# Maxima, reciprocals and copies of two attention heads in one instruction each, over two adjacent PSUM banks

### What is the reference?

```python
def _L0_attn_ref(resid, W_Q, W_K, W_V, W_out, b_out):      # 16 heads of 64, 8 key/value groups
    ...
    scores = jnp.einsum('bqgre,bkge->bgrqk', q, k) / jnp.sqrt(jnp.float32(D_HEAD))
    scores = jnp.where(causal_mask, jnp.float32(-1000000.0), scores)
    probs = jax.nn.softmax(scores, axis=-1)
    z = jnp.einsum('bgrqk,bkge->bqgre', probs, v)
    ...
def _L0_xattn_ref(x, context, Wq, Wk, Wv, Wout, bout):     # 8 heads of 64, context 512 x 192
    ...
    sim = jnp.einsum('bihd,bjhd->bhij', q, k) * SCALE
    attn = jax.nn.softmax(sim, axis=-1)
    out = jnp.einsum('bhij,bjhd->bihd', attn, v).reshape(b, n, HEADS * DIM_HEAD)
    return out @ Wout + bout

x = _layernorm(x + _L0_attn_ref(x, ...), axis=-1)          # stage 0
x = _layernorm(x + _L0_xattn_ref(x, ctx_768, ...), axis=-1)  # stage 1
...                                                        # stages 2 to 5
```

### Which lines change?

For a pair of units there is now one reduction over two adjacent score banks (128 x 2 x keys), one reciprocal of two sums, and one copy of both transposed blocks. VectorE takes the copies of every second pair and ScalarE those of the others, where before each took one head of every pair. The maxima wait for both scores, the reciprocals for both exponentials, and the first transposes of a pair for both engines' earlier copies. To make banks adjacent, all eight are one tensor; the other stages use slices of it. Exponentials, GpSimd's scaling and all of TensorE's work stay one instruction (or group) per unit.

```diff
--- before.py
+++ after.py
@@ -329,12 +329,12 @@
             copy_z(j // (QT * A.group))
 
 
-def pool_attention(nc, pool, A, b, norm_row=None, keys=unit_keys):
+def pool_attention(nc, pool, A, b, norm_row=None, keys=unit_keys, together=1):
     U = QT * A.heads
     for u in range(U):
         nk = keys(A, u) * P
         pr = A.probs[:, u % P_SLOTS, 0:nk]
-        pool.wait_ge(A.rinv_ready, at(b, U, u + 1))
+        pool.wait_ge(A.rinv_ready, at(b, U // together, u // together + 1))
         apart(pool, A.passed["pool"])
         nc.gpsimd.tensor_scalar(pr, pr, A.rinv[:, u:u + 1], 1.0, ALU.mult, ALU.mult).then_inc(A.probs_ready, 1)
         if norm_row is not None and u == 5:
@@ -378,14 +378,16 @@
         pe.wait_ge(A.probs_ready, at(b, U, u + 1))
         if u < 2:
             pe.wait_ge(A.y_added, at(b, QT, 0))
-        pe.wait_ge(A.probsT_copied[u % 2], at(b, U // 2, u // 2))
+        if u % 2 == 0:
+            for e in range(2):
+                pe.wait_ge(A.probsT_copied[e], at(b, U // 4, (u // 2 + 1 - e) // 2))
         for k in range(pair_keys(A, u)):
             last = nc.tensor.transpose(A.TB[u % 2][:, k * P:(k + 1) * P], A.probs[:, u % P_SLOTS, k * P:(k + 1) * P], A.ident)
         last.then_inc(A.probsT_ready, 1)
 
     def values(pair):
         for e in range(2):
-            pe.wait_ge(A.probsT_copied[e], at(b, U // 2, QT * (pair + 1)))
+            pe.wait_ge(A.probsT_copied[e], at(b, U // 4, QT // 2 * (pair + 1)))
         pe.wait_ge(A.z_copied, at(b, A.heads // 2, pair - 1))
         for k in range(QT):
             c0 = k * P if A.causal else 0
@@ -405,16 +407,16 @@
             values((i - PAIR_VALUES_LAG) // (2 * QT))
 
 
-def pair_copy(nc, eng, A, b, u):
-
-    U = QT * A.heads
-    pair, qt, j = pair_unit(u)
-    n = pair_keys(A, u)
-    eng.wait_ge(A.probsT_ready, at(b, U, u + 1))
+def pair_copy(nc, eng, A, b, w):
+
+    W = QT * A.heads // 2
+    pair, qt, _ = pair_unit(2 * w)
+    n = pair_keys(A, 2 * w)
+    eng.wait_ge(A.probsT_ready, at(b, 2 * W, 2 * w + 2))
     eng.wait_ge(A.values_done, at(b, A.heads // 2, pair - 1))
-    out = A.probsT[:, pair % 2, j, 0:n, qt * P:(qt + 1) * P]
-    in_ = A.TB[u % 2][:, 0:n * P].rearrange("p (k q) -> p k q", k=n)
-    if j == 0:
+    out = A.probsT[:, pair % 2, :, 0:n, qt * P:(qt + 1) * P]
+    in_ = A.TB_pair[:, :, 0:n * P].rearrange("p j (k q) -> p j k q", k=n)
+    if w % 2 == 0:
         nc.scalar.activation(out, in_, ACT.Copy).then_inc(A.probsT_copied[0], 1)
     else:
         nc.vector.tensor_copy(out, in_).then_inc(A.probsT_copied[1], 1)
@@ -425,48 +427,50 @@
 
     def exps(u):
         nk = pair_keys(A, u) * P
-        act.wait_ge(A.negmax_ready, at(b, U, u + 1))
+        act.wait_ge(A.negmax_ready, at(b, U // 2, u // 2 + 1))
         act.wait_ge(A.probsT_ready, at(b, U, u - P_SLOTS + 1))
         nc.scalar.activation(A.probs[:, u % P_SLOTS, 0:nk], A.S[u % PAIR_BANKS][:, 0:nk], ACT.Exp,
                              bias=A.negmax[:, u:u + 1], accum_out=A.sums[:, u:u + 1]).then_inc(A.exp_done, 1)
 
-    for i in range(U + PAIR_LAG):
-        v = i - PAIR_LAG
-        if v >= 0 and v % 2 == 0:
-            pair_copy(nc, act, A, b, v)
+    for i in range(0, U + PAIR_LAG, 2):
+        w = (i - PAIR_LAG) // 2
+        if w >= 0 and w % 2 == 0:
+            pair_copy(nc, act, A, b, w)
         if i < U:
             exps(i)
+            exps(i + 1)
 
 
 def dve_pair_attention(nc, dve, A, b, norm_row=None):
     U = QT * A.heads
 
-    def negmax(u):
-        nk = pair_keys(A, u) * P
-        dve.wait_ge(A.scores_ready, at(b, U, u + 1))
-        nc.vector.tensor_reduce(A.negmax[:, u:u + 1], A.S[u % PAIR_BANKS][:, 0:nk], AX, ALU.max, negate=True).then_inc(A.negmax_ready, 1)
-
-    def rinv(u):
-        dve.wait_ge(A.exp_done, at(b, U, u + 1))
-        nc.vector.reciprocal(A.rinv[:, u:u + 1], A.sums[:, u:u + 1]).then_inc(A.rinv_ready, 1)
+    def negmax(w):
+
+        nk = pair_keys(A, 2 * w) * P
+        dve.wait_ge(A.scores_ready, at(b, U, 2 * w + 2))
+        nc.vector.tensor_reduce(A.negmax[:, 2 * w:2 * w + 2], A.S_pairs[w % 2][:, :, 0:nk], AX, ALU.max, negate=True).then_inc(A.negmax_ready, 1)
+
+    def rinv(w):
+        dve.wait_ge(A.exp_done, at(b, U, 2 * w + 2))
+        nc.vector.reciprocal(A.rinv[:, 2 * w:2 * w + 2], A.sums[:, 2 * w:2 * w + 2]).then_inc(A.rinv_ready, 1)
 
     def copy_z(pair):
         dve.wait_ge(A.values_done, at(b, A.heads // 2, pair + 1))
         nc.vector.tensor_copy(A.zT[:, pair, :], A.Z[pair % 2]).then_inc(A.z_copied, 1)
 
-    for i in range(U + PAIR_VALUES_LAG + 2):
-        if norm_row is not None and i == 4:
+    for w in range((U + PAIR_VALUES_LAG) // 2 + 1):
+        if norm_row is not None and w == 2:
             dve_moments(nc, dve, A, norm_row)
-        if norm_row is not None and i == 10:
+        if norm_row is not None and w == 5:
             dve_result(nc, dve, A, norm_row)
-        if i < U:
-            negmax(i)
-        if 1 <= i <= U:
-            rinv(i - 1)
-        v = i - PAIR_LAG
-        if 0 <= v < U and v % 2 == 1:
+        if w < U // 2:
+            negmax(w)
+        if 1 <= w <= U // 2:
+            rinv(w - 1)
+        v = w - PAIR_LAG // 2
+        if 0 <= v < U // 2 and v % 2 == 1:
             pair_copy(nc, dve, A, b, v)
-        v = i - PAIR_VALUES_LAG - 2
+        v = 2 * w - PAIR_VALUES_LAG - 2
         if v >= 0 and v % (2 * QT) == 0:
             copy_z(v // (2 * QT))
... 
@@ -490,7 +494,8 @@
-        banks = [psum(f"bank{i}") for i in range(8)]
+        all_banks = root.enter_context(nc.psum_tensor("banks", [P, 8, T], F32))
+        banks = [all_banks[:, i, :] for i in range(8)]
...
@@ -652,7 +657,8 @@
-                L.S, L.TB, L.Z = [banks[i][:] for i in range(PAIR_BANKS)], [banks[4][:], banks[5][:]], [banks[6][:], banks[7][:]]
+                L.S, L.TB, L.Z = [banks[i] for i in range(PAIR_BANKS)], [banks[4], banks[5]], [banks[6], banks[7]]
+                L.S_pairs, L.TB_pair = [all_banks[:, 0:2, :], all_banks[:, 2:4, :]], all_banks[:, 4:6, :]
...
@@ -760,9 +766,9 @@
-                        pool_attention(nc, pool, L, 0, keys=pair_keys)
+                        pool_attention(nc, pool, L, 0, keys=pair_keys, together=2)
                         with nc.Fori(0, NB - 1, engines=[ET.Pool]) as b:
-                            pool_attention(nc, pool, L, b + 1, norm_row=b, keys=pair_keys)
+                            pool_attention(nc, pool, L, b + 1, norm_row=b, keys=pair_keys, together=2)
```

More of the change, by code:

```diff
@@ L608, in common @@
             L.bias, L.per = bias, per
-            L.tokens, L.residual, L.h, L.result, L.xT, L.J = tokens[:], residual[:], hbuf[:], result[:], xT[:], [banks[6][:], banks[7][:]]
+            L.tokens, L.residual, L.h, L.result, L.xT, L.J = tokens[:], residual[:], hbuf[:], result[:], xT[:], [banks[6], banks[7]]
             L.ident, L.ident_bf, L.future, L.minus_half, L.consts_loaded = ident, ident_bf, future, minus_half, consts_loaded
@@ L630, in attention_of @@
             L.z_bias, L.z_part, L.heads, L.group, L.z_step, L.z_rows, L.causal = None, z_step * group, heads, group, z_step, z_rows, causal
-            L.S, L.TB, L.Z = [banks[i][:] for i in range(S_BANKS)], [banks[3][:], banks[4][:]], banks[5][:]
+            L.S, L.TB, L.Z = [banks[i] for i in range(S_BANKS)], [banks[3], banks[4]], banks[5]
             L.probs, L.probsT = take(P_SLOTS, T), take(2, QT, T)
@@ L797, in narrow_cross_attention @@
                 L.ctx_in = lambda b: a["ctxT"][bass.ds(b, 1)].rearrange("o (k p) t -> p (o k) t", p=96)
-                ST, S, Z, J = [banks[0][:], banks[1][:]], [banks[i][:] for i in range(2, 5)], banks[5][:], [banks[6][:], banks[7][:]]
+                ST, S, Z, J = [banks[0], banks[1]], [banks[i] for i in range(2, 5)], banks[5], [banks[6], banks[7]]
                 stT_ready, exp_done, s_ready, max_done = sem("stT_ready"), sem("exp_done"), sem("s_ready"), sem("max_done")
@@ L1463, in gated_experts @@
                 peak, total, inverse = take(QT), take(QT), take(QT)
-                Y, G, WB = ([banks[3 * i + j][:] for i in range(2)] for j in range(3))
+                Y, G, WB = ([banks[3 * i + j] for i in range(2)] for j in range(3))
                 route_step, shifted_ready, exps_ready, gates_ready = sem("route_step"), sem("shifted_ready"), sem("exps_ready"), sem("gates_ready")
@@ L1730, in project @@
                                 for n, (xa, wa) in enumerate(parts):
-                                    last = nc.tensor.matmul(banks[m % RING][:], xa, wa, start=(n == 0), stop=(n == len(parts) - 1))
+                                    last = nc.tensor.matmul(banks[m % RING], xa, wa, start=(n == 0), stop=(n == len(parts) - 1))
                                 last.then_inc(moe_ready, 1)
@@ L1882, in project @@
                                 part = product[m // 2 % 3][:, 8 * half:8 * half + 8, :]
-                                nc.vector.tensor_tensor(part, banks[m % RING][:].rearrange("p (e d) -> p e d", e=8),
```

(3 more changed lines are left out.)

### What does the profiler show before the change?

The page is one execution under the profiler, slowest core; times in us unless marked ns, Lnnn a source line. Parts: engine busy times, 40 slices in busy tenths (PEclk is TensorE's granted clock), DMA queues, the critical chain, the costliest instruction groups (busy, mean ns, idle before and its releaser), DMA issues. The chain is left out here.

```text
span 4956.6 us, 75110 instructions
## 1 busy us (share of the span) xinstructions
PE 4303.2 (87%) x20452; PEld 2628.1 (53%) x20452; DVE 2625.3 (53%) x7652; ACT 1921.4 (39%) x5069; POOL 1180.2 (24%) x2226
## 2 busy tenths in 40 slices
PE   7888888889889977888868888888789999799998
PEld 4555555544444445666645555555433333387877
DVE  4444444445455465545546666666566666343333
ACT  4333433334334331111136666666445555311111
POOL 2222222223223232323323334343300000000000
PEclk9999999999999988988989999999889999799999
DMA  1000000010000010000010000000244443100000
GB/s 59 13 13 13 13 13 13 9 55 20 16 24 24 16 45 13 13 25 13 16 38 14 13 13 14 14 14 9 100 107 115 110 107 83 31 13 25 13 25 13
DMA packets 121866, 160.62 MB, mean 32 GB/s; under 512 B 14132, under 2 KB 88628, under 8 KB 120628
## 3 DMA queue, kind: packets, MB, share of 16 engines
q1 hardware_dynamic: 121656, 158.52, 11.1%
HBM read 107.04 MB, written 50.86 MB: 32 GB/s over the span
## 5 line engine op out<-in xcount | busy, mean ns | idle before, releaser
L339 POOL TENSOR_SCALAR arena<-arena 128x512 f32<-128x512 f32 (+3 forms) x800 | 464.6, 583 | 1326.3 <-DVE arena L451 1262.1
L430 ACT ACTIVATE arena<-bank,arena 128x512 f32<-128x512 f32 (+3 forms) x768 | 439.6, 578 | 285.4 <-DVE arena L447 281.7
L447 DVE TENSOR_REDUCE arena<-bank 128x1 f32<-128x512 f32 (+3 forms) x768 | 415.3, 546 | 227.7 <-PE bank L374 138.5
L383 PE MATMUL bank<-consts,arena 128*128 128x128 f32 x2304 | 391.8, 290 | 134.7 <-DVE arena L420 99.8
L1308 DVE TENSOR_REDUCE arena<-bank 128x1 f32<-128x512 f32 x512 | 339.5, 687 | 208.6 <-PE bank L1081 203.8
L151 ACT ACTIVATE arena<-bank 128x512 f32<-128x512 f32 (+2 forms) x192 | 107.8, 562 | 840.1 <-PE bank L121 389.5
L383 PEld LDWEIGHTS bank<-consts,arena 128*128 128x128 f32 x2304 | 250.4, 143 | 304.1 <-POOL arena L339 164.2
L1235 ACT ACTIVATE arena<-bank 128x512 f32<-128x512 f32 x512 | 295.7, 597 | 289.4 <-PE bank L1092 275.4
L222 POOL TENSOR_TENSOR small<-small,consts 128x4 f32<-128x4 f32 x48 | 49.0, 1021 | 1459.2 <-DVE small L202 1459.2
L370 PE MATMUL bank<-arena 64*128 64x512 f32 (+3 forms) x1536 | 360.9, 536 | 9.5 <-ACT arena L430 7.6
L1497 PE MATMUL bank<-experts_parts 128*128 128x512 f32 x1440 | 350.8, 394 | 15.0 <-DVE experts_parts L1619 14.4
(11 more groups left out here) (244 smaller groups left out, 8121.3 us busy)
## 6 DMA issues: line engine op xcount, KB each, us to landing
tokens_after<-result SPq DMA_DIRECT2D x40, 512.0 KB, 3.2
tokens<-tokens_after SPq DMA_DIRECT2D x40, 512.0 KB, 4.1
residual<-tokens_after SPq DMA_DIRECT2D x40, 512.0 KB, 3.9
l1x_q_rows<-arena_parts SPq DMA_DIRECT2D x24, 512.0 KB, 3.8
l1x_k_rows<-arena_parts SPq DMA_DIRECT2D x24, 512.0 KB, 3.8
arena_parts<-l1x_q_rows SPq DMA_DIRECT2D x64, 192.0 KB, 4.6
arena_parts<-l1x_k_rows SPq DMA_DIRECT2D x64, 192.0 KB, 5.0
tokens<-in_x_dram SPq DMA_DIRECT2D x8, 512.0 KB, 4.2
```

Of the source, the lines that this page charges most:

```text
L339: nc.gpsimd.tensor_scalar(pr, pr, A.rinv[:, u:u + 1], 1.0, ALU.mult, ALU.mult).then_inc(A.probs_ready, 1)
L383: last = nc.tensor.transpose(A.TB[u % 2][:, k * P:(k + 1) * P], A.probs[:, u % P_SLOTS, k * P:(k + 1) * P], A.ident)
L430: nc.scalar.activation(A.probs[:, u % P_SLOTS, 0:nk], A.S[u % PAIR_BANKS][:, 0:nk], ACT.Exp, bias=A.negmax[:, u:u + 1], accum_out=A.sums[: ...
L447: nc.vector.tensor_reduce(A.negmax[:, u:u + 1], A.S[u % PAIR_BANKS][:, 0:nk], AX, ALU.max, negate=True).then_inc(A.negmax_ready, 1)
```

### How fast was the old version?

| What | Value |
| --- | --- |
| Median of 3 executions | 4975.03 us |
| Profiled execution, its own time | 4959.43 us |
| Its span | 4956.6 us |
| Mean granted TensorE clock (share of full) | 0.942 |
| TensorE matmuls busy | 4303.2 us (87%) |
| VectorE busy | 2625.3 us (53%) |
| ScalarE busy | 1921.4 us (39%) |
| GpSimd busy | 1180.2 us (24%) |

### What did the forecast say?

TensorE was taken as tied to VectorE and ScalarE by short loops. Stage 1's 34 us and stage 0's 32 us, against some 15 us of waits removed, gave about +50 us on 4975: 5020 us, range 4940 to 5085.

### Did it help?

Change in run time: +2.3%.

The kernel with the change takes 5076.14 us (median of four executions, 5074.48 to 5090.82) against 4965.35 us before (4950.94 to 4977.13, all executions counted). The ratio is 1.0227, with a 95% interval of 1.0196 to 1.0259: about 111 us slower. Its profiled execution spans 5073.4 us, the one before 4956.6 us.

The account below looks back on a forecast made before the run.

Parts of the forecast that it names:

- the hand-overs: Stages 0 and 1, the loop from scores to transposes: added latency between engines, 0.3 us in 5.1 us for two full pairs.
- The saving: VectorE in stages 0 and 1: 0.2 to 0.3 us less work a pair, about 90 us over 384 pairs, little on the path.
- The copy: A pair's copy: about 1.2 us on VectorE or 1.0 us on ScalarE, both transpose banks held meanwhile.
- one chain through VectorE: Two full pairs: reductions, reciprocal, copy, transposes, scores and hand-overs in sequence, 5.1 us against 4.4, so 0.35 us a pair.
- 32 us taken for stage 0 without a chain: Stage 0's 64 groups, with one to four key tiles: 0.5 us taken for each, 32 us.
- the term for the loop: Pairs in stages 0 and 1: longer loops cost 34 us in stage 1 and 32 us in stage 0.
- The 4.4 us: Stage 1 before the change: loop time for two full pairs, where one pair's scores followed the last after 2.21 us.
- the values always let the others catch up: After every fourth pair the values let the other engines catch up, so only three pairs of four pay.
- The first head's reciprocal: On VectorE: it now waits for both exponentials, listed as added latency with no size of its own.
- The 15 us given back: TensorE's waits for VectorE: some 15 us of the present waits go, set against the added cost.
- The other side: Rival: VectorE's queue length delays transposes; a shorter one removes most of 97 us, about 4900 us; faster by over 0.5% 0.21.

### Why was the prediction right in direction and too small?

The forecast was 5020 us, about 50 us slower, with 60% for slower by over 0.5%. The measured time is 5076.14 us, 111 us slower, ratio 1.0227 (1.0196 to 1.0259). The direction and the kind of cause were right: less VectorE work bought with longer hand-overs on the path that feeds TensorE. The sum came to half of the measured loss, because it charged the hand-overs only between the pairs of a row and put the end of each row at nothing.

**Main cause.** Two longer hand-overs, of the maxima and of the copies. With the reciprocals alone merged the kernel took 4948.34 us (ratio 0.9976); with the maxima merged as well 5012.42 us (1.0103), 64 us more; with the copies merged as well it is the changed kernel (1.0227), again 64 us more. The first of these kernels also loses 26 us between rows that the other two do not, so the maxima would cost some 90 us, an estimate. TensorE's idle time ahead of the transposes goes the same way: 134.7 us before, then 112.9, 155.6 and 211.9 us. The merged maximum starts after both scores and delivers both heads at the end of 1.22 us; the exponentials, the reciprocals behind the next pair's reduction, and GpSimd's two scalings follow late, and TensorE's waits for GpSimd ahead of the transposes, 28.1 us before, were 103.9 us with the reciprocals alone merged, 151.2 us with the maxima too and 118.1 us in the full change, where 69.5 us for VectorE's copy and 15.0 us for ScalarE's come on top. The merged copy holds both transpose banks through 1.0 to 1.2 us on one engine, while only about 1.1 us of scores lie between two pairs' transposes.

**The saving, and that it is off the path.** The prediction put VectorE's saving at about 90 us and said that little of it would count. The page shows 52.4 us less busy time, and the kernel is slower: right in kind, the saving itself put too high.

**The copy.** The prediction had it at 1.2 us on VectorE and 1.0 us on ScalarE, with both banks held; a copy of 1024 elements took 1.22 and 1.02 us. It named serial copying and locking together as the cost, and that held. The kernel with two copies in turn on one engine, each freeing its bank, took 5016.82 us (1.0097); the kernel with both banks locked but the copies on two engines took 5023.38 us (1.0109). By the medians only both together cost the further 64 us; in the profiled executions that holds in stage 0, while in stage 1 both kernels kept more than half of what the merged copy adds there, measured from a single short execution with the copies apart.

**The end of each row, left out.** This is the step that failed. The prediction counted one chain through VectorE, 5.1 us for two full pairs against 4.4, charged 0.35 us for three pairs of four, and let nothing else grow: 34 us in stage 1, and 32 us taken for stage 0 without a chain. From the first to the last scores of a row a typical row of stage 1 took 51.2 us against 47.2, 4.0 us more where the sum has 4.2; over all eight rows the stage grew by 37 us there, and stage 0 by 41 us. So the term for the loop came out near in stage 1 and 9 us short in stage 0. But behind the last scores no scores of the row are left to fill the waits. From there to the last values a typical row of stage 1 took 8.54 us against 7.06, and the values themselves 5.1 to 5.2 us against 3.65. These two stretches grew by 27 and 17 us over both stages, 44 us that stand in no term of the sum.

**Inside the loop, near by some luck.** The 4.4 us doubled one gap between scores of 2.21 us; the last two gaps of four pairs before were 2.44 and 2.21 us, 4.65 in sum, and after they are 2.68 and 2.87 us, 5.55. The sum took both sides too short; the last gap after is set by late probabilities, which it left out. Nor did the values always let the others catch up: over the second values of a row of stage 1 the scores lie 7.91 us apart, 6.80 before. On the other side the fourth gap of a row shrank from 3.83 to 2.53 us.

**The first head's reciprocal.** The prediction listed its wait for both exponentials among the costs. That step was wrong: merged alone, the reciprocals made the kernel 0.24% faster (interval 0.05 to 0.43%), since VectorE hardly stopped for an exponential any more (112.7 us of idle time before, 7.8 us in that kernel).

**The 15 us given back.** The prediction took this off for VectorE waits that would vanish. TensorE's waits for VectorE's copy ahead of the transposes did fall, from 99.8 to 69.5 us, but the waits for GpSimd rose by 90.0 us, and none of the 15 us shows in the time.

**The clock, left out.** Part of the loss is TensorE at half clock. The values that close a row of stage 1 took 5.02 us and more in place of 3.65; in one row of stage 0 the granted clock was 0.50 of full speed between 418 and 420 us, just ahead of values that took 4.02 us, 2.37 at full clock. It was not new: five of the eight rows of stage 0 closed at the low clock before (4.22 to 4.53 us). After, all 16 rows do, and so does the fourth group of values in every row of stage 0. Over full clock the values took 10.1 us before and 43.0 us after, so about 33 us of the 111 are this, and they lie inside the stretches counted above; TensorE's busy time over the whole span grew by 27.0 us. In the windows the grant falls behind stretches with idle time in TensorE (3.35 of 5 us busy), so it may well follow from the longer waits. No run held the clock and kept the waits: that it follows from them is argued, and its share is an estimate.

**The other side.** The prediction's rival was that a shorter VectorE queue would remove most of the 97 us of waits and give 4900 us. One part of it is real: with the reciprocals alone merged, no waits of note for VectorE's copy are left ahead of the transposes. But 103.9 us of waits for GpSimd stood in their place, and the time fell by 12 us only, or some 38 us without the idle time between rows (an estimate).

The Trainium skill says in "Perfetto Trace Analysis", section "Optimizing Scalar/DVE Operations": "If Scalar/Vector aren't saturated, but are causing bubbles on other engines, breaking up instructions may allow work to be completed sooner." The runs agree: cutting the merged copy in two, on the same engine, took the kernel from 5076.14 to 5016.82 us.

### What carries over to other kernels?

Merge two instructions over adjacent banks only where the engine that runs them is the limit; where it is half idle, ask when the first result comes and how long the inputs are held. Here a merged result of 128 x 2 sums, which nobody needed early, was free or a little better, while merging the maxima and the copies, 1.2 us operations on the way from scores to transposes, cost 1.3% and 1.2%. And test parts of such a change on top of each other as well as alone: merged copies cost 190 us by themselves and 64 us behind merged maxima and reciprocals, mainly because the order of waits in VectorE's list differs. Count the end of each row apart: there is less other work there to fill a longer wait, and here it held 44 us of the loss.

### What did the runs show of the hardware?

- Merging over two banks saves little work: a reduction over 2 x 512 took 1221 ns (group mean in stages 0 and 1) against 681 ns for 512, and a VectorE copy of 1024 elements 1218 ns against 690. Back to back, two single reductions already started about 0.6 us apart.
- In the kernel with only the reciprocals merged, stage 0's attention gained and most of the gain was given back. A row's attention, from its first scores to the end of its last values, took 83.3 us (86.6 before), but behind it VectorE stood for 2.44 us with nothing to wait for in the profile, TensorE idled 2.95 us, and then ran 5 us at half clock:

```profile
394.64 0.69 DVE L152 TENSOR_SCALAR xT<-banks 128x512 f32<-128x512 f32 x1 [2.44 <-issue]
395.43 2.90 PE L121 MATMUL banks<-xT,weights_even 128*128 128x512 f32 x3 [2.95 <-DVE xT L152]
```

```profile
395.00:400.00 5.00, 4.57 (x6) 2.02 (x7) 0.33 (x1) 0.60 (x1) 0.00 (x0) 0.50 0.01 2
```

  What holds VectorE there was not tested; it comes where its loop over the rows begins anew, in six rows, 14.5 us in all. The kernels with the copies alone and with the maxima alone merged show it too, in six rows each, the other five kernels do not. The traces point to a wait for instructions: in all 18 places an 8 KB packet of a queue that carries instructions (q14) starts 1.9 to 2.1 us before VectorE goes on, and that queue moved 186 to 193 packets in these three kernels, 130 to 164 in the others.
